# Graph convolution with residual and layer norm on one core: the SBUF start addresses of TensorE's operands in another order

## The chip, the cores and the metric

One Trainium2 chip, one of its cores. The metric is the device time of one execution in microseconds (us), from several runs of the same program. One more execution is recorded by the hardware profiler, and every row below is from that one.

## What is computed

For each of 32 graphs `n`, with `x[n]` of 256 x 256 and `adj[n]` of 256 x 256:

```python
def hypergraph_conv(x, adj, W, b):
    H = (adj != 0).astype(x.dtype)
    w = adj.reshape(N, -1)[:, :C]                 # first row of adj
    xw = jnp.einsum('ncd,hd->nch', x, W)
    Dn = jnp.einsum('nce,ne->nc', H, w)           # then 1/Dn where > 0
    Be = H.sum(axis=1)                            # then 1/Be where > 0
    m = Be[:, :, None] * jnp.einsum('nce,nch->neh', H, xw)
    out = Dn[:, :, None] * jnp.einsum('nce,neh->nch', H, m)
    return out + b
...
h = jax.nn.relu(hypergraph_conv(x, adj, W1, b1))  # 256 -> 512 features
h = layer_norm(h, gamma, beta)
y = hypergraph_conv(h, adj, W2, b2)               # 512 -> 256 features
x = _layernorm(x + (y + x))
```

## The kernel before

The kernel forms one 256 x 256 matrix per graph, A = H diag(1/B) H^T, and uses it in both convolutions. All large products are single-precision products on TensorE in the type `float32r`. To keep the accuracy, an operand is split into a high part (the value rounded to `float32r`) and a low part (the rest), and a product is three matmuls: high by high, high by low, low by high. That is why nearly every name comes in a pair, `p_hi` and `p_lo`, and so on.

A matmul has two operands in SBUF. The **stationary** one (128 x 128) is loaded into the array by a weight load of its own, which runs while the matmul ahead of it is at work. The **streamed** one (128 x 256 here) then passes through. In the call `pe.matmul(out, stationary, streamed)` the second argument is the stationary one. In the profile's names, `out<-streamed,stationary` (so `zr<-w_hi,p_hi` streams W1 past P).

The program is written by hand, engine by engine, with a semaphore for every hand-over. The graphs go through *slots*: in slot i TensorE does, in this order (function `slot` at L568):

| part, lines | stationary | streamed | matmuls of 256 columns |
|---|---|---|---|
| `hidden` t=0, 1 (L444, L453): P by W1 | `p_hi`, `p_lo` | `w1_hi`, `w1_lo` | 24 |
| `aggregate_y` of graph i-1 (L491, L496): A by y | `a_hi`, `a_lo` | `y_hi`, `y_lo` | 12 |
| `build_a` of graph i+1 (L388, L390) | `ht` | `hb_hi`, `hb_lo` | 8 (4 of them 258 columns) |
| `transpose_r` (L462) | `r` | `ident` | 8 transposes of 128 columns |
| `aggregate_x` of graph i+1 (L403, L408): x by A | `x_hi`, `x_lo` | `a_hi`, `a_lo` | 12 |
| `project` t=0, 1 (L474, L479): r by W2 | `r_hi`, `r_lo` | `w2_hi`, `w2_lo` | 24 |

So a slot has 80 matmuls and 8 transposes. VectorE (DVE), ScalarE (ACT) and GpSimd (POOL) do the splits into high and low, the biases and ReLU, the statistics of both layer norms, and the reciprocals. SyncE (SP) issues the loads, the stores and the transposes of H by DMA. The slots of TensorE, DVE, ACT, POOL and SP overlap by one or two graphs. Nothing in this order depends on where a tensor lies.

SBUF tensors are allocated by `sb(...)` in the order in which they are declared (L66 to L146), each rounded up to a multiple of 32 bytes per partition. In the built program the first of them, `ident`, starts at byte 16512 of the partition. The `fill...` tensors are never read or written; they only shift what follows. Every slice that a matmul takes (`at`, `cols`, `k`, `t`) is a multiple of 512 bytes away from its tensor's start, so that the start modulo 512 is one number for each operand.

Of the kernel before, what the change touches and what calls it, by code (L numbers as in the profile page):

```python
# [34 lines left out]
F32R = mybir.dt.float32r  # L35
# [3 lines left out]
P = 128  # L39
# [4 lines left out]
def hypergraph_resnorm_kernel(nc, x, adj, W1, b1, gamma, beta, W2, b2, out):  # L44
    N, C, DI = x.shape
    DH = W1.shape[0]
    DO = W2.shape[0]
    CT, ET, DT, HT_, OT = C // P, C // P, DI // P, DH // P, DO // P
# [6 lines left out]
    with ExitStack() as ctx:  # L55
        def sb(name, shape, dt=F32):
            return ctx.enter_context(nc.sbuf_tensor(name, shape, dt))
# [5 lines left out]
            return ctx.enter_context(nc.semaphore(name))  # L63


        ident = sb("ident", [P, P])  # L66
        ident_b = sb("ident_b", [P, P], BF16)
        eps = sb("eps", [P, 1])
        fill0 = sb("fill0", [P, 24])


        w1_hi = sb("w1_hi", [P, DT, DH], F32R)
        w1_lo = sb("w1_lo", [P, DT, DH], F32R)
        w2_hi = sb("w2_hi", [P, HT_, DO], F32R)
        w2_lo = sb("w2_lo", [P, HT_, DO], F32R)
        fill32 = sb("fill32", [P, 8])
        hb_hi = sb("hb_hi", [P, ET, 2 * C], F32R)
        hb_lo = sb("hb_lo", [P, ET, C], F32R)
        y_hi = sb("y_hi", [P, CT, DO], F32R)
        y_lo = sb("y_lo", [P, CT, DO], F32R)  # L80
        fill64 = sb("fill64", [P, 8])
        p_hi = sb("p_hi", [P, DT, C], F32R)
        p_lo = sb("p_lo", [P, DT, C], F32R)
        r_hi = sb("r_hi", [P, HT_, C], F32R)
        r_lo = sb("r_lo", [P, HT_, C], F32R)
        fill96 = sb("fill96", [P, 8])
        a_hi = [sb(f"a_hi{j}", [P, CT, C], F32R) for j in range(2)]
        a_lo = [sb(f"a_lo{j}", [P, CT, C], F32R) for j in range(2)]
        ht = sb("ht", [P, ET, C], F32R)
        fill160 = sb("fill160", [P, 16])  # L90
        x_hi = sb("x_hi", [P, CT, DI], F32R)
        x_lo = sb("x_lo", [P, CT, DI], F32R)
        r = sb("r", [P, CT, DH])
# [1255 lines left out]
```

## Time and profile before

| | |
|---|---|
| median of 3 runs | 346.16 us (345.39 to 346.47) |
| the profiled execution, its own time | 346.35 us |
| its span (first to last instruction) | 344.5 us |
| TensorE clock granted, mean | 0.995 |
| PE (matmul) busy | 334.2 us, 97%, 2865 matmuls and transposes |
| DVE busy | 324.8 us, 94% |
| ACT busy | 250.1 us, 73% |
| POOL busy | 207.3 us, 60% |

The busy time of PE counts overlapping instructions once, and the ends of matmuls are modelled by the profiler. How fast TensorE goes is therefore read from the distance between the starts of successive matmuls, not from its busy share. The profile's chain of waits follows the work that ended last backwards, and merges successive matmuls of one line into one piece with a count; the length of a piece divided by its count is that distance.

### The profile page before, as it was taken

How to read it: one execution, taken by the hardware profiler on the slowest of the kernel's cores; microseconds unless marked ns; L12 is line 12 of the kernel's file. 1: busy time of each engine (PE TensorE's matmuls, PEld its weight loads, DVE VectorE, ACT ScalarE, POOL GpSimd, SP SyncE). 2: the span in 40 equal slices, each digit the busy share in tenths (PEclk: the TensorE clock that was granted, in tenths of full speed). 3: DMA queues.
4: the chain of work that ended last, by engine and by line, in shares of the span. 5: the costliest groups of instructions: out<-in, count | busy, mean ns of one | idle time of the engine just before them, and what ended most of it. 6: DMA issues, size and time to landing. Idle time of an engine off the chain costs nothing.

```text
span 344.5 us, 10536 instructions
## 1 busy us (share of the span) xinstructions
PE 334.2 (97%) x2865; PEld 330.6 (96%) x2865; DVE 324.8 (94%) x1089; ACT 250.1 (73%) x596; POOL 207.3 (60%) x257
## 2 busy tenths in 40 slices
PE   7899999999999999999999999999999999999992
PEld 6799999999999999999999999999999999999982
DVE  3889999999999999999999999999999999999885
ACT  5678667787767777776777777677877767787644
POOL 2446677555577755557765556776555677655420
PEclk9999999999999999999999999999999999999997
DMA  7622232223333232233322223332332333221002
GB/s 225 220 49 79 76 110 98 73 76 80 103 107 107 76 92 76 77 106 107 106 65 93 86 76 107 107 106 68 78 97 77 107 107 98 70 50 44 30 33 91
DMA packets 31726, 31.27 MB, mean 91 GB/s; under 512 B 17984, under 2 KB 18912, under 8 KB 31712
## 3 DMA queue, kind: packets, MB, share of 16 engines
q1 hardware_dynamic: 31568, 30.98, 30.1%
q8 instruction: 6, 0.10, 0.1%
q10 hardware_dynamic: 144, 0.13, 0.1%
q14 instruction: 8, 0.07, 0.1%
HBM read 18.78 MB, written 8.39 MB: 79 GB/s over the span
## 4 chain that ended last, share of the span: by engine, by line
PE 92%; DMA 3%; DVE 2%; SPq 2%; issue 1%; ACT 0%; DVEq 0%
PE ys L474 17%; PE zr L444 16%; PE ps L403 9%; PE ys L479 8%; PE zr L453 8%; PE qs L491 8%; PE zr L462 8%; PE ps L408 4%; PE aps L388 4%; PE aps L390 4%; PE qs L496 4%; DMA adj_in<-in_adj_dram 3%; DVE v L677 0%; SPq L310 0%; DVE r_lo L763 0%
## 5 line engine op out<-in xcount | busy, mean ns | idle before, releaser
L1245 POOL TENSOR_TENSOR hb_hi<-ht,edge_inv 128x512 fp32r<-128x512 f32 x30 | 31.6, 1055 | 105.4 <-DVE edge_inv L900 100.8
L1103 ACT ACTIVATE r<-v 128x512 f32<-128x512 f32 x64 | 40.4, 632 | 42.8 <-DVE v L677 42.8
L444 PE MATMUL zr<-w_hi,p_hi 128*128 128x256 f32 x256 | 64.7, 277 | 0.0
L444 PE MATMUL zr<-w_lo,p_hi 128*128 128x256 f32 x256 | 64.5, 276 | 0.0
L474 PE MATMUL ys<-w_hi,r_hi 128*128 128x256 f32 x256 | 61.4, 277 | 0.6 <-ACT r_hi L1108 0.5
L474 PE MATMUL ys<-w_lo,r_hi 128*128 128x256 f32 x256 | 61.2, 276 | 0.0
L1238 POOL TENSOR_TENSOR y_lo<-y,y_hi 128x256 fp32r<-128x256 f32 x63 | 46.6, 757 | 15.5 <-ACT y_hi L1097 15.4
L677 DVE SCALAR_TENSOR_TENSOR v<-zr,node_inv,b_all 128x512 f32<-128x512 f32 x64 | 47.7, 745 | 3.2 <-PE zr L453 1.3
L453 PE MATMUL zr<-w_hi,p_lo 128*128 128x256 f32 x256 | 50.2, 277 | 0.0
L1274 POOL TENSOR_TENSOR x_lo<-x_in,x_hi 128x512 fp32r<-128x512 f32 x32 | 46.8, 1462 | 5.2 <-DVE hb_lo L639 5.2
L474 PEld LDWEIGHTS ys<-w_hi,r_hi 128*128 128x128 f32 x256 | 48.2, 188 | 1.0 <-issue 1.0
L444 PEld LDWEIGHTS zr<-w_hi,p_hi 128*128 128x128 f32 x256 | 48.0, 188 | 0.1
L444 PEld LDWEIGHTS zr<-w_lo,p_hi 128*128 128x128 f32 x256 | 48.1, 188 | 0.0
L474 PEld LDWEIGHTS ys<-w_lo,r_hi 128*128 128x128 f32 x256 | 48.1, 188 | 0.0
L683 DVE BATCH_NORM_STATS2 st<-r 128x6 f32<-128x512 f32 x64 | 44.0, 687 | 3.0
L1097 ACT CAST y_hi<-y 128x256 fp32r<-128x256 f32 x64 | 25.9, 407 | 24.3 <-DVE y L782 24.2
L763 DVE TENSOR_TENSOR r_lo<-zr,r_hi 128x512 fp32r<-128x512 f32 x64 | 42.2, 661 | 0.0
L1283 POOL TENSOR_TENSOR res<-x,b_all 128x512 f32<-128x512 f32 x32 | 41.1, 1285 | 0.0
L1108 ACT CAST r_hi<-zr 128x512 fp32r<-128x512 f32 x64 | 34.5, 590 | 8.7 <-PE zr L462 8.7
L479 PE MATMUL ys<-w_hi,r_lo 128*128 128x256 f32 x256 | 39.7, 277 | 0.1
L878 DVE TENSOR_SCALAR h<-adj_in 128x512 bf16<-128x512 f32 x32 | 33.9, 1060 | 5.5 <-DMA adj_in<-in_adj_dram 5.5
L453 PEld LDWEIGHTS zr<-w_hi,p_lo 128*128 128x128 f32 x256 | 38.6, 188 | 0.0
(131 smaller groups left out, 989.7 us busy)
## 6 DMA issues: line engine op xcount, KB each, us to landing
adj_in<-in_adj_dram SPq DMA_DIRECT2D x32, 256.0 KB, 2.8
x_in<-in_x_dram SPq DMA_DIRECT2D x32, 256.0 KB, 2.6
out_dram<-out_sb SPq DMA_DIRECT2D x31, 256.0 KB, 2.0
w_in<-in_L_gnn_W_dram SPq DMA_DIRECT2D x2, 512.0 KB, 5.7
h_cols<-h SPq DMA_TRANSPOSE x30, 2.9
gamma_all<-in_L_gnn_gamma_dram SPq DMA_DIRECT2D x1, 256.0 KB, 5.3
b_all<-in_L_gnn_b_dram SPq DMA_DIRECT2D x1, 256.0 KB, 6.8
beta_all<-in_L_gnn_beta_dram SPq DMA_DIRECT2D x1, 256.0 KB, 8.9
```

The lines of the kernel that those rows point to most:

```text
L444: pe.matmul(z_ps[t][:, cols], p_hi[:, k, at], w[:, k, cols], start=(k == 0 and w is w1_hi), stop=False)
L453: ins = pe.matmul(z_ps[t][:, cols], p_lo[:, k, at], w1_hi[:, k, cols], start=False, stop=(k == DT - 1))
L474: pe.matmul(y_ps[t], r_hi[:, k, at], w[:, k, :], start=(k == 0 and w is w2_hi), stop=False)
L479: ins = pe.matmul(y_ps[t], r_lo[:, k, at], w2_hi[:, k, :], start=False, stop=(k == HT_ - 1))
L677: dve.scalar_tensor_tensor(v[:, t, :], z_ps[t][:, :], node_inv[j % 2][:, t:t + 1], b1_all[:, :], ALU.mult, ALU.add).then_inc(v_tile, 1)
L683: dve.bn_stats(st[:, t, :], r[:, t, :]).then_inc(st1_tile, 1)
L763: dve.tensor_tensor(r_lo[:, 2 * k:2 * k + 2, :], r_ps[k], r_hi[:, 2 * k:2 * k + 2, :].bitcast(F32), ALU.subtract).then_inc(r_lo_tile, 1)
L1103: act.activation(r[:, t, :], v[:, t, :], ACT.Relu).then_inc(r_tile, 1)
L1108: act.copy(r_hi[:, 2 * k:2 * k + 2, :], r_ps[k]).then_inc(r_hi_tile, 1)
L1238: pool.tensor_tensor(y_lo[:, t, :], y[:, t, :], y_hi[:, t, :].bitcast(F32), ALU.subtract).then_inc(y_lo_tile, 1)
L1274: pool.tensor_tensor(x_lo[:, :, :], x_in[j % 2][:, :, :], x_hi[:, :, :].bitcast(F32), ALU.subtract).then_inc(x_lo_done, 1)
L1283: pool.tensor_tensor(res[j % 2][:, :, :], x2[:, :, :], b2_all[:, :].unsqueeze(1).broadcast_to([P, CT, DO]), ALU.add).then_inc(res_done, 1)
```

## The change

It alters the order of the declarations and the sizes of the fillers, so that the start addresses of the SBUF tensors differ. No instruction is added, removed or put elsewhere: each of the five engines has the same instructions in the same order.

```diff
+        fill_i = sb("fill_i", [P, 104])
         ident = sb("ident", [P, P])
         ident_b = sb("ident_b", [P, P], BF16)
         eps = sb("eps", [P, 1])
-        fill0 = sb("fill0", [P, 24])
+        fill0 = sb("fill0", [P, 48])
+        p_hi = sb("p_hi", [P, DT, C], F32R)
+        p_lo = sb("p_lo", [P, DT, C], F32R)
+        r_hi = sb("r_hi", [P, HT_, C], F32R)
+        r_lo = sb("r_lo", [P, HT_, C], F32R)
+        ht = sb("ht", [P, ET, C], F32R)
+        fill32 = sb("fill32", [P, 8])
         w1_hi = sb("w1_hi", [P, DT, DH], F32R)
         w1_lo = sb("w1_lo", [P, DT, DH], F32R)
         w2_hi = sb("w2_hi", [P, HT_, DO], F32R)
         w2_lo = sb("w2_lo", [P, HT_, DO], F32R)
-        fill32 = sb("fill32", [P, 8])
         hb_hi = sb("hb_hi", [P, ET, 2 * C], F32R)
         hb_lo = sb("hb_lo", [P, ET, C], F32R)
+        a_hi = [sb(f"a_hi{j}", [P, CT, C], F32R) for j in range(2)]
+        a_lo = [sb(f"a_lo{j}", [P, CT, C], F32R) for j in range(2)]
+        fill64 = sb("fill64", [P, 8])
         y_hi = sb("y_hi", [P, CT, DO], F32R)
         y_lo = sb("y_lo", [P, CT, DO], F32R)
-        fill64 = sb("fill64", [P, 8])
-        p_hi = sb("p_hi", [P, DT, C], F32R)
-        p_lo = sb("p_lo", [P, DT, C], F32R)
-        r_hi = sb("r_hi", [P, HT_, C], F32R)
-        r_lo = sb("r_lo", [P, HT_, C], F32R)
-        fill96 = sb("fill96", [P, 8])
-        a_hi = [sb(f"a_hi{j}", [P, CT, C], F32R) for j in range(2)]
-        a_lo = [sb(f"a_lo{j}", [P, CT, C], F32R) for j in range(2)]
-        ht = sb("ht", [P, ET, C], F32R)
-        fill160 = sb("fill160", [P, 16])
+        fill512 = sb("fill512", [P, 112])
         x_hi = sb("x_hi", [P, CT, DI], F32R)
         x_lo = sb("x_lo", [P, CT, DI], F32R)
```

The start addresses of the two built programs, modulo 512 bytes, as *stationary / streamed*:

| part | before | after |
|---|---|---|
| `hidden`: p / W1 | 64 / 0 | 0 / 32 |
| `project`: r_hi, r_lo / W2 | 64 / 0 | 0 / 32 |
| `aggregate_y`: A / y | 96 / 32 | 32 / 64 |
| `build_a`: ht / hb | 96 / 32 | 0 / 32 |
| `aggregate_x`: x / A | 160 / 96 | 0 / 32 |
| `transpose_r`: r / ident | 160 / 128 | 0 / 32 |

Before, the stationary operand of each of the first five starts 64 bytes above the streamed one; after, 32 bytes below it. All large tensors declared behind `x_lo` (the inputs, `v`, `y`, the results) start at 160 modulo 512 before and at 0 after.

## Rows read from the trace of the kernel before

**Rows 1.** Page, busy time, share of the span and instructions of each engine
```profile
PE 334.2 (97%) x2865; PEld 330.6 (96%) x2865; DVE 324.8 (94%) x1089; ACT 250.1 (73%) x596; POOL 207.3 (60%) x257
```

**Rows 2.** Waits of PE over the whole span: total us, times, longest
```profile
PE ys L522 <- POOL ident_b L1310: 1.9, 1, 1.9
PE zr L462 <- DVE v L677: 0.8, 1, 0.8
PE ys L474 <- ACT r_hi L1108: 0.5, 1, 0.5
PE aps L388 <- POOL hb_hi L1245: 0.5, 1, 0.5
```

**Rows 3.** Windows: stretch, its us, each engine's busy us (count), PEclk, DMA share, GB/s
```profile
0.00:10.00 10.00, 7.96 (x50) 7.06 (x51) 4.48 (x16) 6.25 (x15) 2.46 (x10) 1.00 0.78 243
10.00:20.00 10.00, 8.74 (x70) 7.68 (x68) 8.75 (x27) 7.23 (x18) 6.60 (x6) 1.00 0.57 180
100.00:200.00 100.00, 100.00 (x875) 100.00 (x874) 97.98 (x330) 74.92 (x179) 64.39 (x80) 1.00 0.31 92
330.00:344.50 14.50, 7.59 (x57) 6.62 (x55) 10.59 (x43) 6.19 (x14) 1.12 (x2) 0.88 0.20 73
```

**Rows 4.** Chain of waits, about one slot: start us, us, what
```profile
102.57 0.91 PE ys L474 x8
103.48 0.45 PE ys L479 x4
...
105.29 0.45 PE zr L444 x4
...
108.02 0.47 PE qs L491 x4
...
109.43 0.12 PE aps L388
...
110.38 0.87 PE zr L462 x8
111.25 0.47 PE ps L403 x4
...
112.43 0.23 PE ps L408 x2
```

**Rows 5.** Source lines from 60 to 300 us: count, duration ns min/median/max
```profile
L474 PE MATMUL ys<-w_hi,r_hi x192: 276/276/276, 62.0 to 296.2; 128*128 128x256 f32 x192
L453 PE MATMUL zr<-w_hi,p_lo x192: 276/276/282, 65.2 to 299.5; 128*128 128x256 f32 x192
L491 PE MATMUL qs<-y_hi,a_hi x94: 281/281/281, 67.5 to 299.9; 128*128 128x256 f32 x94
L390 PE MATMUL aps<-hb_lo,ht x92: 277/282/284, 69.0 to 291.8; 128*128 128x256 f32 x92
L403 PE MATMUL ps<-a_hi,x_lo x96: 281/281/281, 60.7 to 293.8; 128*128 128x256 f32 x96
L408 PE MATMUL ps<-a_lo,x_hi x96: 281/281/281, 61.1 to 294.1; 128*128 128x256 f32 x96
L462 PE MATMUL zr<-ident,r x192: 272/273/273, 59.7 to 292.7; 128*128 128x128 f32 x192
```

**Rows 6.** Groups by line over the span: busy us, mean ns, idle before
```profile
L444 PE MATMUL zr<-w_hi,p_hi 128*128 128x256 f32 x256 | 64.7, 277 | 0.0
L453 PE MATMUL zr<-w_hi,p_lo 128*128 128x256 f32 x256 | 50.2, 277 | 0.0
L479 PE MATMUL ys<-w_hi,r_lo 128*128 128x256 f32 x256 | 39.7, 277 | 0.1
```

**Rows 7.** One matmul pair in the stretch 107.7 to 107.75 us: duration ns min/median/max
```profile
L453 PE MATMUL zr<-w_hi,p_lo x2: 276/279/282, 107.6 to 107.7; 128*128 128x256 f32 x2
```

## Prediction

> **What bounds the kernel now.** I read the page's engine shares first [rows 1]: PE is busy 97% of the span, DVE 94%, so either could be the bound. The waits decide [rows 2]: PE waits for another engine four times in the whole run, 3.7 us in all, and in the windows [rows 3] it is busy without a gap from 100 to 200 us while DVE has 97.98 of 100 us. A slot is thus as long as TensorE needs to issue its 80 matmuls and 8 transposes, and DVE has 2% to spare. The clock is 1.00 there, the 2.4 GHz level; no part of what follows is a matter of the clock. Startup (0 to 20 us, PE 7.96 and 8.74 of 10) and the tail from 330 us [rows 3] hang on DMAs and hand-overs, and few matmuls run there.
>
> The chain of waits shows the distance between matmuls [rows 4]. Project and hidden, which stream the weights, run from 102.57 to 108.02 us: 48 matmuls in 5.45 us, 113.5 ns each. Aggregate_y runs from 108.02 to 109.43: 12 in 1.41, 117.5 ns. Build_a takes 109.43 to 110.38: 8 in 0.95, 119 ns, and four of them have two columns more. Aggregate_x takes 111.25 to 112.66 (112.43 plus 0.23): 12 in 1.41, 117.5. The slot is 112.66 - 102.57 = 10.09 us. So matmuls of one shape, one type and the same clock come in two speeds, and no wait explains it. The durations by line say the same more finely [rows 5]: 276 ns wherever weights are streamed, 281 (277 to 284 in build_a) elsewhere. Their ends are modelled, but the duration follows the distance to the next start: 5 ns more here, 4 to 5 ns more in the chain.
>
> **What the two speeds have in common with addresses.** The change touches nothing but addresses, so I ask what in the trace depends on them. The relation "stationary 64 bytes above streamed" is the same in all five parts and cannot make the difference. What does differ: in hidden and project both operands start at multiples of 64 (64 and 0), in the three slow parts both start 32 beyond one (96/32, 96/32, 160/96). The two boundaries between such parts tell the operands apart, since during a matmul the array streams its operand while it loads the next matmul's stationary one:
> - The last matmul of hidden streams W1 (at 0) while `a_hi` (at 96) is loaded for aggregate_y. It is the one that takes 282 instead of 276 [rows 7], which is also the maximum of L453 in [rows 5]. A stationary operand off a multiple of 64 is enough.
> - The last matmul of aggregate_x streams `a_lo` (at 96) while `r_hi` (at 64) is loaded for project. Not one of the 96 of L408 is under 281 [rows 5]. A streamed operand off a multiple of 64 is enough too, and here the stationary one is 32 bytes below it modulo 512: exactly the new relation.
>
> **The change part by part.** It adds no instruction, wait, or DMA, and moves none.
> 1. *Hidden and project* go from 64/0 to 0/32. Both operands aligned becomes streamed operand off by 32, the case of the second boundary. There are six groups of 256 such matmuls (three of them, all with a mean of 277, in [rows 6]), 1536 in all. The price of one: 281 - 276 = 5 ns by duration [rows 5], 117.5 - 113.5 = 4 ns by the chain [rows 4]. I take 4.9, near the duration, since the second boundary is the nearest pair and stands in that row. 1536 x 4.9 = 7.5 us, less the last matmul of hidden in each of 31 slots, which is slow already (0.2 us): **+7.4 us**. All of it lies on PE, which ends every slot [rows 2, 3]. Ends: 4.0 ns each gives +6.0; 6 ns (282 in [rows 7]) gives +9.2.
> 2. *Aggregate_x and build_a*, 20 per slot, stay with a streamed operand off a multiple of 64; the stationary one comes to 0. By the second boundary that brings nothing: **0**, between -1 and +1 ns each, +-0.6 us.
> 3. *Aggregate_y* goes from 96/32 to 32/64: streamed aligned, stationary not, the case of [rows 7]. **0**. Lower end: if only the streamed operand counts inside a part, its 12 x 31 fall back to 276, -1.8 us.
> 4. *Transposes* go from 160/128 to 0/32. They take 272 to 273 ns [rows 5], 109 apart (0.87 by 8 in [rows 4]), and no row has them at other addresses. The bounds are the 5 ns of point 1 either way: 256 x 5 = +-1.3 us; I take **0**, since one operand is off a multiple of 64 both before and after.
> 5. *DVE, ACT, POOL and DMA* get new addresses as well. I cost this at nothing: DVE has 2% to spare, 0.2 us per slot, and gains another 0.23 from the longer slot, ACT and POOL far more [rows 3].
>
> Against these rows stands a rule. The Trainium skill, "SBUF — State Buffer", section "Who interferes with whom", gives TensorE two independent read ports, one for the streamed operand and one for the weight load, and says that it never waits on anyone; the page's specifications give SBUF lines of 16 bytes, and every tensor here starts on a multiple of 32. By that page the sum would be 0 instead of 7.4. The 276 and 281 ns of [rows 5] speak against it without proving the cause.
>
> The sum is +7.4 us on the profiled execution's 346.35: **353.7 us**. That execution is 0.19 above the median of the runs, 346.16; for a median I say 353.5. The forecast's own range adds the ends: down to +6.0 - 1.8 = 4.2 with something of points 2 and 4 (351), up to 9.2 + 0.6 + 1.3 = 11.1 (357).
>
> **The rivals.**
> - *A, faster: only the stationary operand's address counts.* Then p, r, ht and x, all at 0, load quickly, and 20 matmuls per slot (aggregate_x, build_a) drop from 281 to 276 while aggregate_y stays: 20 x 31.5 x 4.5 = 2.8 us, **343.5**. It decides if the slow last matmul of aggregate_x is only an after-effect of the slow loads ahead of it. Or the relation matters by itself, and 32 below suits the array better than 64 above: at the most TensorE would run to DVE's bound, 0.2 us a slot, 6 us, 340. For it: a single matmul per slot is all that shows the new pair. Against it: all 96 of L408 are slow, and the first matmul of project, right behind, is at 276 at once [rows 5]; an after-effect would have to stop at that very instruction.
> - *B, no change: the address is not the cause.* The slow parts also differ by streaming data that ACT, DVE and POOL have just written, while weights are static. Then 281 and 276 stay where they are, 346.35. This is also the page's case above. Against it: the first boundary streams static W1 past P and is slow.
> - *C, much slower: the new relation, held for a run of matmuls, costs more than at one boundary.* The nearest price is the 284 of build_a, its slowest [rows 5]. With 8 ns on 1536 and 3 on the other 1024 of 256 columns: 12.3 + 3.1, **361.7**.
>
> **How the numbers follow.** The forecast gets 0.66, A 0.18, B 0.10, C 0.06. A measurement of this kernel can tell about 0.3%, 1.04 us, from no change. Faster is A, 0.18; same is B, 0.10; slower is the forecast and C, 0.72. The likeliest case alone is 351 to 357. The range reaches down over B to 345.5 and up to 358; outside lie A and most of C. With most of the chance on one side the point stays 353.5.
>
> **What would show each step.** In the profile of the changed kernel: L444, L453, L474, L479 at 281 to 282 ns instead of 276, and 24 of them in some 2.83 us of the chain instead of 2.72; L403, L408, L491 and L496 still at 281; L462 at 273; a slot of 10.32 to 10.33 us; PE without waits from 60 to 300 us; DVE's share in 100 to 200 us down from 97.98 to about 96. If L403 and L388 go to 276 and the weights' lines stay there, A is right. If no duration moves, B. If weights' lines take 284 and more, C. The forecast is also wrong if a wait on DVE appears in PE's list, as the bound would have moved.

## The result and the profile after

| | before | after |
|---|---|---|
| median of 4 runs each | 346.32 us (345.39 to 347.84) | 350.60 us (349.88 to 351.03) |
| ratio, 95% interval | | 1.0119 (1.0098 to 1.0140) |
| span of the profiled execution | 344.5 us | 349.0 us |

Slower by 4.3 us; the forecast was 7.2 above the median, 353.5, its sign right and its size too large. The measurement lies inside the stated range of 345.5 to 358, but the forecast's own case, 351 to 357, starts just above it.

The source lines from 60 to 300 us answer to [rows 5] (count, duration ns min/median/max):

```profile
L474 PE MATMUL ys<-w_hi,r_hi x191: 277/278/281, 62.5 to 299.9; 128*128 128x256 f32 x191
L474 PE MATMUL ys<-w_lo,r_hi x190: 277/280/280, 62.6 to 299.8; 128*128 128x256 f32 x190
L453 PE MATMUL zr<-w_hi,p_lo x184: 274/279/281, 65.7 to 293.3; 128*128 128x256 f32 x184
L491 PE MATMUL qs<-y_hi,a_hi x92: 278/280/283, 68.0 to 294.3; 128*128 128x256 f32 x92
L390 PE MATMUL aps<-hb_lo,ht x94: 280/283/286, 59.8 to 295.6; 128*128 128x256 f32 x94
L408 PE MATMUL ps<-a_lo,x_hi x96: 277/279/281, 61.5 to 297.9; 128*128 128x256 f32 x96
L462 PE MATMUL zr<-ident,r x192: 270/272/273, 60.2 to 296.5; 128*128 128x128 f32 x192
```

The weights' lines, 276 to the nanosecond before, now range from 277 to 281 with a median near 279. The slow lines, 281 before, are a little quicker (L408: median 279). Where there were two speeds there is now nearly one, spread out; only build_a (L390) is a little slower than before, 283 instead of 282.

The chain of waits through one slot answers to [rows 4] (start us, us, what):

```profile
103.58 0.93 PE ys L474 x8
104.52 0.47 PE ys L479 x4
...
106.38 0.47 PE zr L444 x4
...
109.18 0.47 PE qs L491 x4
...
110.58 0.12 PE aps L388
...
111.54 0.87 PE zr L462 x8
112.42 0.47 PE ps L403 x4
...
113.59 0.23 PE ps L408 x2
```

Project and hidden take 103.58 to 109.18, 5.60 us for 48 matmuls, 116.7 ns each, where it was 5.45 and 113.5. Aggregate_y and aggregate_x take 1.40 us each for 12, 116.7 ns again. The slot has grown from 10.09 to 10.24 us (103.58 to 113.82), and 31 slots of 0.15, 4.65 us, account for the 4.5 us of the span within the rounding.

The waits of PE and the windows answer to [rows 2] and [rows 3] (in the window: its us, busy us of PE, PEld, DVE, ACT, POOL):

```profile
PE ys L522 <- POOL ident_b L1310: 1.9, 1, 1.9
PE zr L462 <- DVE v L677: 0.8, 1, 0.8
PE ys L474 <- ACT r_hi L1108: 0.5, 1, 0.5
PE aps L388 <- POOL hb_hi L1245: 0.4, 1, 0.4
PE aps L388 <- ACT hb_hi L1046: 0.2, 1, 0.2
```

```profile
100.00:200.00 100.00, 100.00 (x861) 100.00 (x861) 97.21 (x325) 74.56 (x179) 62.71 (x79) 1.00 0.34 89
```

The waits are the same to 0.1 us: 3.8 us in all, 3.7 before (the last row, of 0.2 us, is new). PE has 861 matmuls and transposes in 100 us instead of 875, at the same clock. The whole change is in how far apart TensorE starts its matmuls.

### The profile page after: what moved, and what is told of

The parts are those of the page before. It is cut to its first block, busy times and chain, and to the rows that moved or that the text cites. A ratio compares the mean times of both kernels' runs of the same rounds, so it can differ in the third digit from the quotient of the medians.

```text
span 349.0 us, 10536 instructions
## 1 busy us (share of the span) xinstructions
PE 338.7 (97%) x2865; PEld 335.1 (96%) x2865; DVE 328.2 (94%) x1089; ACT 250.4 (72%) x596; POOL 206.8 (59%) x257
## 4 chain that ended last, share of the span: by engine, by line
PE 92%; DMA 2%; DVE 2%; SPq 1%; issue 1%; ACT 0%; DVEq 0%
PE ys L474 17%; PE zr L444 17%; PE ys L479 9%; PE ps L403 8%; PE zr L453 8%; PE qs L491 8%; PE zr L462 8%; PE ps L408 4%; PE aps L388 4%; PE aps L390 4%; PE qs L496 4%; DMA adj_in<-in_adj_dram 2%; DVE v L677 0%; SPq L310 0%; DVE r_lo L763 0%
## 5 line engine op out<-in xcount | busy, mean ns | idle before, releaser
L444 PE MATMUL zr<-w_hi,p_hi 128*128 128x256 f32 x256 | 65.8, 280 | 0.0
L444 PE MATMUL zr<-w_lo,p_hi 128*128 128x256 f32 x256 | 65.7, 279 | 0.0
L474 PE MATMUL ys<-w_hi,r_hi 128*128 128x256 f32 x256 | 62.9, 280 | 0.6 <-ACT r_hi L1108 0.5
L474 PE MATMUL ys<-w_lo,r_hi 128*128 128x256 f32 x256 | 62.8, 279 | 0.0
L474 PEld LDWEIGHTS ys<-w_hi,r_hi 128*128 128x128 f32 x256 | 48.0, 187 | 1.0 <-issue 1.0
L444 PEld LDWEIGHTS zr<-w_lo,p_hi 128*128 128x128 f32 x256 | 48.3, 189 | 0.0
L474 PEld LDWEIGHTS ys<-w_lo,r_hi 128*128 128x128 f32 x256 | 48.3, 189 | 0.0
L444 PEld LDWEIGHTS zr<-w_hi,p_hi 128*128 128x128 f32 x256 | 48.0, 187 | 0.1
L479 PE MATMUL ys<-w_hi,r_lo 128*128 128x256 f32 x256 | 40.6, 279 | 0.1
L1139 ACT ACTIVATE out_sb<-t_sb,shift,rstd 128x256 f32<-128x256 f32 x62 | 34.1, 595 | 1.7 <-DVE shift L744 1.7
```

Source lines behind the costliest of these rows:

```text
L444: pe.matmul(z_ps[t][:, cols], p_hi[:, k, at], w[:, k, cols], start=(k == 0 and w is w1_hi), stop=False)
L474: pe.matmul(y_ps[t], r_hi[:, k, at], w[:, k, :], start=(k == 0 and w is w2_hi), stop=False)
L479: ins = pe.matmul(y_ps[t], r_lo[:, k, at], w2_hi[:, k, :], start=False, stop=(k == HT_ - 1))
```

## The experiments

Three theories stood at the start. **T1**, the prediction's: a matmul is fast only if both operands start on multiples of 64. **T2**: the slow parts are slow because their data are fresh. **T3**: addresses of other engines' tensors carry part of the cost. After the first four kernels I added **T4**: only the difference of the two addresses counts. Numbers in the diffs are starts modulo 512; in the kernels fillers produce them. Ratios are against the kernel before, with 95% intervals. The *relation* of a part is its stationary start minus its streamed one; the *boundary* into a part is the start of its stationary operand minus that of the operand streamed just ahead of it. The *mean distance* of a part runs from its first start to the next part's first start, divided by its matmuls; in aggregate_x it runs from the second matmul, because the first one follows the transposes and takes about 200 ns in every run.

**e1.** All operands on multiples of 64, all relations still 64.

```diff
-hb, y at 32; A, ht at 96; x at 160
+hb, y at 0;  A, ht at 64; x at 128
```

> The kernel before with y and hb at 0, A and ht at 64, x at 128 modulo 512: every stationary operand still 64 bytes above the streamed one, but all ten on multiples of 64. Theory T1 (a matmul is fast only if both operands start on multiples of 64): L491, L496, L388, L390, L403, L408 fall from 281 to 276 ns, the slot from 10.09 to 9.95 us, the time from 346.3 to about 341.8 us. Theory T2 (the slow parts are slow because their operands are freshly written data, not for their addresses; 32 below costs by itself): those lines stay at 281, 346.3 us.

Measured: its executions fall into two groups, 344.09, 344.62, 345.48 and 351.17, 351.41, 352.27 us. The ratio of the first group alone is 0.9952 (0.9918 to 0.9985), which is no estimate for the kernel; the median of all six is 348.3. The profiled execution is the 351.17:

```profile
L444 PE MATMUL zr<-w_lo,p_hi x184: 280/281/281, 64.3 to 293.3; 128*128 128x256 f32 x184
L491 PE MATMUL qs<-y_hi,a_hi x92: 281/281/281, 67.8 to 294.6; 128*128 128x256 f32 x92
L408 PE MATMUL ps<-a_lo,x_hi x96: 276/277/281, 60.5 to 298.1; 128*128 128x256 f32 x96
```

T1 falls. W1 and P kept their addresses, 0 and 64, and L444 went from 276 to 281. A part's speed is not a property of its own two addresses alone. The same execution even changes over on its way. From 44 to 64 us that line reads

```profile
L444 PE MATMUL zr<-w_lo,p_hi x16: 276/276/276, 44.2 to 56.5; 128*128 128x256 f32 x16
```

and the slot that starts at 64.20 us is the one from which it stays at 281. In it TensorE is held up twice. The first matmul of hidden is followed after 138 ns instead of 113, and from the next one on the distances are 117 and 118; the wait that the list of waits shows comes three matmuls later:

```profile
64.20 0.30 PE L444 MATMUL zr<-w_hi,p_hi 128*128 128x256 f32 x1
65.30 0.50 PE L453 MATMUL zr<-w_hi,p_lo 128*128 128x256 f32 x2 [0.44 <-DVE p_lo L922]
```

In the two slots before it hidden, aggregate_y and project run at 113.3 ns (slots of 10.05 us), behind it at 117.8 (slots of 10.27, although aggregate_x is now faster). 0.22 us over the 25 slots that follow is 5.5 us, most of the 7 us between the two groups. T2 falls as well: aggregate_x has changed without any change in how its data are made.

**e2.** The changed kernel, weights' parts back.

```diff
-W1, W2 at 32; p, r_hi, r_lo at 0
+W1, W2 at 0;  p, r_hi, r_lo at 64
```

> The changed kernel with p, r_hi, r_lo at 64 and W1, W2 at 0 again; all else (A, ht, hb, x, y, ident, the tensors behind x_lo) at the changed kernel's addresses. T1: the weights' lines (L444, L453, L474, L479) return to 276 ns, the rest stays near 280, 345.8 to 346.6 us. If the tensors behind x_lo or the operands of other engines cost part of the 4.3 us (theory T3), the time stays above 347.5 us.

Measured 350.38 us, ratio 1.0110 (1.0078 to 1.0142). T1 missed again. From the starts in its trace, the mean distance in project alternates from slot to slot through the whole run, 114.7, 117.6, 114.7, 117.6 ns (once past its first six matmuls it is 113.3 or 117.8), and that in hidden behind it 113.5, 117.8. By this run alone T3 could still have stood.

**e3.** Only the tensors behind `x_lo`.

```diff
-r, h, inputs, v, y, results at 160
+r, h, inputs, v, y, results at 0
```

> The kernel before with only the tensors behind x_lo moved, from 160 to 0 modulo 512 (r, h, the inputs, v, y, the results). T1: nothing, 346.3 us within 0.3%. T3: up to 350 us, with longer DVE, ACT or POOL rows.

Measured 346.67 us, ratio 1.0006 (0.9983 to 1.0030). T3 falls: those addresses cost nothing that can be measured.

**e4.** The kernel before with only the weights' parts changed.

```diff
-W1, W2 at 0;  p, r_hi, r_lo at 64
+W1, W2 at 32; p, r_hi, r_lo at 0
```

> The kernel before with only W1, W2 moved to 32 and p, r_hi, r_lo to 0. T1: the weights' lines take 279 ns on average as in the changed kernel, 48 x 3.3 ns in each slot, 351.3 us; the other lines stay at 281. T3: less than half of that, under 348.5 us.

Measured 353.14 us, ratio 1.0195 (1.0168 to 1.0221). The weights' lines did what was expected (from 60 to 300 us):

```profile
L444 PE MATMUL zr<-w_hi,p_hi x184: 277/278/281, 64.4 to 294.9; 128*128 128x256 f32 x184
L491 PE MATMUL qs<-y_hi,a_hi x92: 276/276/283, 67.2 to 296.3; 128*128 128x256 f32 x92
L408 PE MATMUL ps<-a_lo,x_hi x96: 276/281/388, 60.6 to 299.9; 128*128 128x256 f32 x96
```

But aggregate_y, untouched at 96 over 32, fell from 281 to 276: the same kind of surprise as in e1. What changed for it is the boundary from hidden, +96 before and +64 here, the same as inside the part. The time is 1.8 us over the expectation in spite of it: four slots of this run take 11.11 us instead of 10.21 (differences of the starts of hidden), with single matmuls of L408 at 388. The trace tells what lengthens those slots: the weight loads of the transposes wait for `r` and those of L408 for `a_lo`. Waits of the weight loads (PEld) over the whole span, in this run (first two lines) and in the kernel before (last two):

```profile
PEld ps L408 <- DVE a_lo L770: 1.0, 5, 0.2
PEld zr L462 <- ACT r L1103: 0.9, 5, 0.2
PEld zr L462 <- ACT r L1103: 0.4, 2, 0.2
PEld ps L408 <- DVE a_lo L770: 0.2, 1, 0.2
```

Four waits for `a_lo` more than before, and four long slots. PE's own list does not show them, since the modelled duration of a matmul (276 ns) covers most or all of the 208 to 350 ns to the next start in those slots. With DVE within 2% of TensorE, a hand-over is now and then late, and so e4 by its total is no clean measure of the weights' share. e9 below is.

**e5.** Everything 32 bytes higher.

```diff
+        fill_0 = sb("fill_0", [P, 8])
         ident = sb("ident", [P, P])
```

> The kernel before with every tensor 32 bytes higher: W at 32, p, r_hi at 96, y, hb at 64, A, ht at 128, x at 192, ident at 160. All relations stay, but the weights' parts come off multiples of 64 and the other three onto them. T1 (multiples of 64): the two speeds swap, 48 matmuls a slot at 281 ns and 32 at 276, 348.5 us. Theory T4 (only the difference of the two addresses counts, within a part and at the boundary from part to part; at 64 the array can run in either of two rhythms, 113.3 or a mean of 117.8 ns, and the boundary decides which): nothing changes, weights at 276, the rest at 281, 346.3 us.

Measured 346.21 us, ratio 0.9982 (0.9962 to 1.0001), and the trace line by line:

```profile
L453 PE MATMUL zr<-w_hi,p_lo x192: 276/276/282, 65.5 to 299.8; 128*128 128x256 f32 x192
L474 PE MATMUL ys<-w_hi,r_hi x192: 276/276/276, 62.4 to 296.6; 128*128 128x256 f32 x192
L491 PE MATMUL qs<-y_hi,a_hi x93: 281/281/281, 67.8 to 300.0; 128*128 128x256 f32 x93
L408 PE MATMUL ps<-a_lo,x_hi x96: 281/281/281, 61.4 to 294.4; 128*128 128x256 f32 x96
```

These are [rows 5] over again, down to the single 282, though every operand has changed sides of the multiples of 64. This is the clean answer between T1 and T4: with a shift of 32 bytes, only the differences of the addresses count.

**e6.** Only the weights' parts higher, by 64, so that all five relations stay and two boundaries change.

```diff
-W1, W2 at 0;  p, r_hi, r_lo at 64
+W1, W2 at 64; p, r_hi, r_lo at 128
```

> The kernel before with only W at 64 and p, r_hi, r_lo at 128: all five relations stay 64, only the boundary from aggregate_x to project goes from -32 to +32 and that from hidden to aggregate_y from +96 to +32. T1: weights stay at 276 ns, 346.3 us. T4: the boundary of -32 is what puts project into the fast rhythm; with +32 project and hidden are at 117 to 118 ns, about 352 us, with no operand moved off a multiple of 64.

Measured 350.29 us, ratio 1.0097 (1.0060 to 1.0134). Line L474 from 60 to 100 us, then from 200 to 300 us of one execution:

```profile
L474 PE MATMUL ys<-w_lo,r_hi x32: 281/281/281, 61.8 to 95.6; 128*128 128x256 f32 x32
L474 PE MATMUL ys<-w_lo,r_hi x80: 276/276/285, 206.5 to 299.6; 128*128 128x256 f32 x80
```

One instruction, one pair of addresses, in one execution: 281 ns for the first slots, 276 later. So there are two rhythms for relation 64, and the addresses do not settle which one a part runs in. My expectation that the boundary of +32 always means the slow one was too simple. The change-over falls on a slot of 11.07 us that starts at 137.2 us, held up as the long slots of e4 were: its project starts at 113 ns, is held up once by 16 ns (129 instead of 113) and goes on at 118, and the next slot's settles at 113. A first long slot, at 64.5 us, changed nothing. The ten executions spread from 347.06 to 351.89 us, as they would if they changed over at different times.

**e7.** Instead the aggregates higher by 64.

```diff
-hb, y at 32; A, ht at 96;  x at 160
+hb, y at 96; A, ht at 160; x at 224
```

> The kernel before with only y, hb at 96, A, ht at 160, x at 224: all five relations stay 64, the boundary from aggregate_x to project becomes -96, that from hidden to aggregate_y +160, ident to x +96. T1: 346.3 us, weights at 276, the rest at 281. T4: each part may settle in either rhythm; at least one of the five parts changes its speed against the kernel before, and none takes a value other than about 113.3 or 117 to 118 ns.

Measured 345.39 us, ratio 0.9963 (0.9946 to 0.9981): 0.4% under the kernel before, and so under both.

```profile
L474 PE MATMUL ys<-w_hi,r_hi x192: 276/276/288, 61.9 to 295.8; 128*128 128x256 f32 x192
L491 PE MATMUL qs<-y_hi,a_hi x95: 275/276/276, 68.0 to 299.9; 128*128 128x256 f32 x95
L408 PE MATMUL ps<-a_lo,x_hi x96: 281/281/282, 60.9 to 293.6; 128*128 128x256 f32 x96
```

Aggregate_y now takes 276 ns as well, and the weights have stayed there. T4's wide expectation (some part changes its rhythm, no third value) is met; it would have been hard to miss.

**e8 and e10.** Other relations in each part. Only the distances within the parts are read.

```diff
-hidden 64, project 64, aggregate_y 64, build_a 64, aggregate_x 64
+hidden 128, project 0, aggregate_y 256, build_a 192, aggregate_x -64    (e8)
+hidden 32, project 96, aggregate_y 160, build_a 224, aggregate_x -128   (e10)
```

> Other relations, stationary minus streamed: hidden +128, project 0, aggregate_y +256, build_a +192, aggregate_x -64. T4 expects a mean distance of its own in each part, between 113.3 and 119 ns, steady within some four matmuls of the start of a part. T1 expects 276 ns in hidden and project and 281 in aggregate_x and aggregate_y.

> More relations: hidden +32, project +96, aggregate_y +160, build_a +224, aggregate_x -128. T4: each part has its own mean between 113.3 and 120 ns. If -32 and 64 are the two best, none of the others is under 116.6 ns except by a fast rhythm of 113.3.

One execution each: 357.64 and 358.07 us. Project at relation 0 in e8, at +96 in e10:

```profile
L479 PE MATMUL ys<-w_hi,r_lo x184: 282/283/283, 64.1 to 296.5; 128*128 128x256 f32 x184
```

```profile
L479 PE MATMUL ys<-w_hi,r_lo x184: 277/280/283, 64.2 to 296.5; 128*128 128x256 f32 x184
```

Mean distances in the parts of 24, from the starts in the traces: relation 128 118.3 ns, 0 119.8, 32 118.3, 96 117.6, against 116.7 for -32 and 113.3 or 117.8 for 64. Aggregate_y: 256 and 160 both 119.3. No other relation tried is better than -32, and only 64 has shown the 113.3 (aggregate_x: -64 117.8, -128 118.5). T4's bound for e8, at most 119 ns, was missed by project (119.8) and aggregate_y (119.3), and so was T1's 276 ns for hidden and project; e10 met its expectation. Both runs also have long slots as in e4, three and five, so their totals are more than the distances alone would make.

**e9.** The changed kernel with nothing but the weights moved, to 96 bytes lower.

```diff
-W1, W2 at 32
+W1, W2 at 448
```

> The changed kernel with only W1 and W2 moved, from 32 to 448 modulo 512: relation 64 again in hidden and project, and the boundaries as before (-32 into project, +96 into aggregate_y); aggregate_y, build_a, aggregate_x and the transposes keep the change's -32. T4: hidden and project back at 113.3 ns, the other parts as in the changed kernel, 345.5 to 346.3 us, so that the whole 4.3 us is the relation of the weights' two parts. Rival T4b: the fast rhythm is caught only out of the rhythm of a part with relation 64, so project stays at 117.8, 351 us. If -32 in the other parts or the transposes costs something too, the time stays above 347.5 us.

Measured 346.23 us, ratio 0.9990 (0.9967 to 1.0012). All 4.3 us are back.

```profile
L444 PE MATMUL zr<-w_hi,p_hi x192: 276/276/276, 65.5 to 300.0; 128*128 128x256 f32 x192
L474 PE MATMUL ys<-w_hi,r_hi x192: 276/276/284, 62.7 to 297.0; 128*128 128x256 f32 x192
L408 PE MATMUL ps<-a_lo,x_hi x96: 277/279/281, 61.8 to 294.8; 128*128 128x256 f32 x96
```

Aggregate_x still runs as in the changed kernel, and so do the transposes; they cost nothing together. T4b falls: project catches the fast rhythm out of a part with -32 too, after three or four matmuls (the maximum of 284).

**e11.** e7 with `ident` where x is.

```diff
-ident at 128
+ident at 224
```

> The kernel with the aggregates 64 bytes higher (y, hb at 96, A, ht at 160, x at 224, W at 0, p, r at 64), and ident at 224 as x is, so that the boundary from the transposes into aggregate_x goes from +96 to 0, the one of the run in which aggregate_x was at 113.8 ns. T4: aggregate_x at 113.8 instead of 117.8, 1.4 us less if project still catches the fast rhythm out of it: 344.0 us; TensorE then has nearly reached DVE (97.8 of 100 us busy), so waits on DVE may take part of it. If project catches the slow one instead, 347 to 350 us.

Measured 345.76 us, ratio 0.9967 (0.9945 to 0.9989): no better than e7. L408 has a median of 281 as before. By the starts, aggregate_x alternates from slot to slot, 117.8 and 116.2 ns, and reaches 113 only in the second half of every other one. A miss for "0 at that boundary gives 113.8"; the move of `ident` also takes the relation of the transposes from +32 to -64, which I did not keep apart.

**e12.** All relations 64, other boundaries.

```diff
-W at 0;   p, r at 64;  hb, y at 32; A, ht at 96;  x at 160; ident at 128
+W at 160; p, r at 224; hb, y at 96; A, ht at 160; x at 224; ident at 224
```

> All relations 64, with W at 160, p, r, x and ident at 224, A and ht at 160, y and hb at 96: the boundary from the transposes into aggregate_x is 0, that from aggregate_x into project 64, as inside a part, and that from hidden into aggregate_y 0. T4: aggregate_x, project and hidden keep the fast rhythm, 60 of 80 matmuls at 113.3 to 113.8 ns, aggregate_y slow at 117.8: 344.7 us. T1 plays no part: streamed and stationary are off multiples of 64 everywhere.

Measured 348.71 us, ratio 1.0066 (1.0040 to 1.0093); six of the seven executions lie between 347.81 and 350.87, one took 354.53 and is not in the ratio. Project and hidden alternate between 113.3 and 117.8 from slot to slot. A miss as well: a boundary alone doesn't tell the rhythm.

## Why the prediction came out as it did

*The bound.* Right for both kernels: PE waited 3.7 us in all before and 3.8 after, and the slot is the sum of its matmuls' distances. The margin is thin, though. Single slots of e4, e6, e8 and e10 took 0.7 to 0.9 us more, and in each of these runs the weight loads wait for `a_lo` as many times more than before as there are long slots (four, two, three, five). In e1, e2, e3, e7, e11 and e12 TensorE waited once, 0.3 to 0.5 us, for `p_lo` at about 65 us.

*Point 1, hidden and project, +7.4 us.* The term was right in kind and alone makes the result (e9), but mis-sized. I took 4.9 ns a matmul, leaning on the one matmul per slot that showed the new pair, the last of aggregate_x. In a run of such matmuls the price is 116.7 - 113.5 = 3.2 ns, and 1536 x 3.2 = 4.9 us. The value was below my lower end of 4.0. That the measured +4.3 us comes near the lower end of the sum, +4.2, is chance: that end had 4.0 ns here and a gain of 1.8 us in aggregate_y. (That end is 350.5 us, written as 351 in the forecast; its upper end of 9.2 leaves out the 0.2 us that the others take off.) The rows at the boundary showed a change from one relation to another, not the relation held.

*The reason behind it.* Wrong; that it gave the right sign was luck. "Off a multiple of 64 is slow" was read from five parts and two boundaries that fit it by chance. e5 has all of them on the other side with the same durations line by line. What counts is the difference of the two addresses (taken modulo 512 throughout; whether the period is shorter, no run tells). That I had set this relation aside, because it is 64 in all five parts and "cannot make the difference", is the step of the argument that failed: the same relation can run in two rhythms, 113.3 and a mean of 117.8 ns. The slow lines of [rows 5] with 256 columns were the second rhythm of the relation that the 276 ns lines have too, and the 282 of [rows 7] is the step from one to the other. So the sum compared the new relation with the fast rhythm in hidden and project, as it should, but priced it with the slow rhythm of the old one.

*Points 2 to 4.* Forecast at 0, and in sum they are: e9 keeps them as changed and is level with before. Singly aggregate_x gained about 1 ns a matmul (117.8 to 116.8) and aggregate_y 0.6, while build_a lost 1.4. In one slot these are 11 and 7 ns gained and 11 lost, next to the 155 ns that hidden and project lost.

*Point 5.* Right: e3, 1.0006. DVE's share fell from 97.98 to 97.21 of 100, less than to the 96 forecast. The slot grew less, which alone would give 96.5; the rest is DVE's busy time in a slot, 9.96 us instead of 9.88. In e9, where all that DVE touches except W lies as in the changed kernel, it is 9.88 again, so those addresses do not make it.

*The rivals.* A is out: L403 stayed near 280 and the weights slowed down. B is out: e1, e4 and e6 move nothing but addresses, and L444 or L474 goes from 276 to between 278 and 281. The Trainium skill, in "SBUF — State Buffer", section "Who interferes with whom", calls TensorE's two read ports independent and says that it never waits on anyone. The prediction drew from this that no address could matter, and that does not hold here: modulo 512, e9 and the changed kernel differ in nothing but where W1 and W2 lie, and they take 0.9990 and 1.0119 of the time before. C is out: no weights' line took 284 throughout.

*What stays open.* Why a relation has a rhythm, and what decides between the two of 64. The boundary goes along with changes (e1, e4, e7 change rhythms by it) but doesn't settle it: e2, e11 and e12 alternate, e1 ends up in either from execution to execution. A short hold-up of TensorE stands at both change-overs within a kept trace, 25 ns in e1 and 16 ns in e6, at unchanged addresses; others, such as the wait for `p_lo` in e3 and e7 and the first long slot of e6, left the rhythm as it was a slot later. No run inserts a hold-up on purpose, so that one causes the other is likely and not shown. The alternation has a rival that no run separates: graphs use the two buffers of A in turn, equal modulo 512 but at different addresses. That the two reads meet in the same piece of SBUF is a guess; no run here shows it.

## What to carry to other kernels

Where TensorE is back to back and bound by nothing else, compare the distances of matmuls of one shape, to the nanosecond; a difference without a wait can be the address of one operand against the other. Moving one tensor tests it, but look at the distances slot by slot and at more than one execution: where two rhythms are possible, one reading can be either. A price read at a single boundary instruction is not the price of the steady state. Before a rule is made from parts that share a property, move everything so that the rule and its rival separate: one filler of 32 bytes (e5) would have refuted mine.

## What the runs showed of the hardware that I had not expected

- With 256 streamed columns of `float32r` at the 2.4 GHz level, the mean distance between matmuls in a part was 113.3 to 119.8 ns with nothing changed but addresses: 116.7 at a difference of -32, 119.8 at 0, and at 64 113.3 or 117.8 by what ran before.
- With relation 64 there are two stable rhythms, 113.3 ns and a mean of 117.8, that can follow each other in one execution, alternate from graph to graph, or split executions of one program into groups 7 us apart (e1: 344.1 to 345.5 and 351.2 to 352.3 us). In e1 and e6 the change falls on a slot in which TensorE was held up.
- Shifting all addresses by 32 bytes changes nothing that can be measured (ratio 0.9982, 0.9962 to 1.0001; e5).
- A wait of TensorE's weight loads can lengthen a slot by 0.9 us and be absent from PE's list of waits (e4: 10.21 to 11.11 us).
